# A gated state-space block: the causal depthwise convolution as a narrow product over tap and channel, on shifted copies of its input fetched through DRAM

**Trace summary.** The page is one execution under the profiler, slowest core; times in us unless marked ns, Lnnn a source line. Parts: engine busy times, 40 slices in busy tenths (PEclk is TensorE's granted clock), DMA queues, the critical chain, the costliest instruction groups (busy, mean ns, idle before and its releaser), DMA issues.

```text
span 3696.6 us, 60353 instructions
## 1 busy us (share of the span) xinstructions
PE 3111.3 (84%) x18424; PEld 2016.5 (55%) x18424; DVE 3452.3 (93%) x2706; ACT 2865.2 (78%) x6127; POOL 3239.0 (88%) x1668
## 2 busy tenths in 40 slices
PE   7788888888888888888888888888888888888866
PEld 4555555555555555555555555555555555555534
DVE  0699999999999999999999999999999999999997
ACT  6777777787777787777787777787777787778766
POOL 0689998999999998998999999998998999989996
PEclk9999999999999999999999999999999999999987
DMA  4233333333333333333333333333333333333331
GB/s 169 101 112 118 124 124 117 124 124 113 126 122 116 125 124 111 125 123 116 124 122 114 125 121 118 125 124 112 124 124 117 124 126 111 129 108 122 120 122 64
DMA packets 203847, 442.80 MB, mean 120 GB/s; under 512 B 18721, under 2 KB 106017, under 8 KB 203522
## 3 DMA queue, kind: packets, MB, share of 16 engines
q1 hardware_dynamic: 203522, 438.75, 34.9%
HBM read 353.62 MB, written 85.07 MB: 119 GB/s over the span
## 4 chain that ended last, share of the span: by engine, by line
POOL 54%; issue 26%; DVE 12%; PE 4%; ACT 2%; POOLq 1%; DMA 1%; SPq 0%; DVEq 0%; ACTq 0%
POOL h L888 38%; POOL dbu L897 9%; DVE h L781 5%; POOL dtx L903 4%; DVE ps_dbu L771 2%; DVE h L794 2%; POOL x_res L919 2%; DVE h L808 2%; PE ps_cvdt L433 1%; ACT dec L677 1%; POOLq L240 1%; PE ps_zo L513 1%; PE ps_in L419 1%; PE ps_sum L499 1%; PE ps_in L446 0%
## 5 line engine op out<-in xcount | busy, mean ns | idle before, releaser
L888 POOL TENSOR_TENSOR h<-h,c_bc 128x1024 f32<-128x1024 f32 x1024 | 2408.6, 2359 | 317.1 <-DVE h L794 256.5
L677 ACT ACTIVATE dec<-rep,a_neg 128x256 f32<-128x256 f32 x3072 | 1282.8, 495 | 249.4 <-DVE h L781 247.9
L781 DVE TENSOR_TENSOR_SCAN h<-dec,ps_dbu 128x1024 f32<-128x1024 f32 x512 | 1168.3, 2282 | 27.8
L499 PE MATMUL ps_sum<-h,fold 128*32 128x256 f32 x8192 | 668.1, 398 | 499.3 <-POOL h L888 494.3
L771 DVE TENSOR_TENSOR ps_dbu<-rep,ps_b 128x1024 f32<-128x1024 f32 x768 | 943.8, 1229 | 33.1 <-DMA rep<-dtx_rows 2.8
L690 ACT ACTIVATE ps_dbu<-rep,a_neg 128x256 f32<-128x256 f32 x1024 | 447.3, 468 | 397.7 <-DVE h L794 396.5
L499 PEld LDWEIGHTS ps_sum<-h,fold 128*32 128x32 f32 x8192 | 162.5, 109 | 889.4 <-POOL h L888 797.7
L794 DVE TENSOR_TENSOR_SCAN h<-dec,ps_dbu 128x512 f32<-128x512 f32 x512 | 595.4, 1204 | 14.7 <-issue 1.1
L897 POOL TENSOR_TENSOR dbu<-rep,b_bc 128x1024 f32<-128x1024 f32 x256 | 605.9, 2367 | 1.7 <-DMA b_bc<-bc_rows 1.7
L808 DVE TENSOR_TENSOR_SCAN h<-ps_dbu,dbu 128x512 f32<-128x512 f32 x512 | 592.8, 1199 | 5.0 <-ACT ps_dbu L690 5.0
L482 PE MATMUL ps_zo<-xz,w_in 128*128 128x256 f32 x2048 | 535.8, 407 | 40.8 <-issue 23.9
(11 more groups left out here) (80 smaller groups left out, 2003.2 us busy)
## 6 DMA issues: line engine op xcount, KB each, us to landing
rep<-dtx_rows SPq DMA_DIRECT2D x512, 512.0 KB, 4.3
dtx_rows<-dtx SPq DMA_DIRECT2D x512, 128.0 KB
x_ln<-x SPq DMA_DIRECT2D x32, 512.0 KB, 6.4
c_bc<-bc_rows SPq DMA_DIRECT2D x128, 128.0 KB, 4.3
x_res<-x SPq DMA_DIRECT2D x32, 512.0 KB, 7.7
gate<-gate_rows SPq DMA_DIRECT2D x32, 512.0 KB, 5.5
out<-x_res SPq DMA_DIRECT2D x32, 512.0 KB, 5.9
w_in<-in_wt SPq DMA_DIRECT2D x2, 2048.0 KB, 16.0
```

Of the source, the lines that this page charges most:

```text
L499: last = nc.tensor.matmul(ps_y[j * CB:(j + 1) * CB, a * T:(a + 1) * T], fold[:, :], h[:, i % NH, j, :], start=False, stop=(n == QN - 1))
L677: last = nc.scalar.activation(dec[:, n, j, :], rep[:, k, 0, j, :], ACT.Exp, scale=a_neg[:, 2 * m + k, j, n:n + 1])
L781: v.tensor_tensor_scan(h[:, n, :, :].rearrange("p c t -> p (c t)"), dec[:, n, :, :].rearrange("p c t -> p (c t)"), ps_dbu[:, :], 0.0, ALU. ...
L888: nc.gpsimd.tensor_tensor(hb, hb, c_bc[:, n, :][:, None, :].to_broadcast([P, NB, T]), ALU.mult).then_inc(s_hc, 1)
```

**Timings so far.**

| | before |
|---|---|
| median of 3 runs | 3696.65 us (3694.91 to 3697.75) |
| the profiled execution's own time | 3698.47 us |
| its span in the trace | 3696.6 us |
| DVE busy | 3452.3 us, 93% |
| POOL busy | 3239.0 us, 88% |
| PE busy | 3111.3 us, 84% |
| ACT busy | 2865.2 us, 78% |
| mean granted TensorE clock | 0.972 |
| DMA | 442.80 MB, 34.9% of 16 engines on the main queue |

**Reference program.**

```python
ada = silu(c) @ ada_w.T + ada_b
shift, scale, gate = split(ada, 3, axis=1)
xn = layernorm(x) * (1 + scale[:, None]) + shift[:, None]
x_in, z = split(xn @ in_proj_w.T, 2, axis=-1)
u = silu(depthwise_causal_conv4(x_in, conv_w) + conv_b)     # per channel, over positions
dt_r, B, C = split(u @ x_proj_w.T, [64, 80], axis=-1)
dt = softplus(dt_r @ dt_proj_w.T + dt_proj_b)
A = -exp(A_log)
# over the positions t:
h = h * exp(dt_t[:, :, None] * A) + (dt_t * u_t)[:, :, None] * B_t[:, None, :]
y_t = einsum('bdn,bn->bd', h, C_t)
y = (y + u * D_param) * silu(z)
out = x + gate[:, None] * (y @ out_proj_w.T)
```

**Modification.** The transposed projection of the input, xs, is stored to a DRAM buffer (one transfer), and four transfers bring it back as xsh: tap j of 32 channels lies on the partitions 32 j to 32 j + 31, read j columns further on, and the four blocks of 32 channels lie side by side in the free dimension. A product with a 128x32 matrix of taps then sums the four taps of 32 channels at once; eight such products make a step's convolution, each into 32 of the 128 partitions of PSUM. The diagonal tap matrices that ACT made are replaced by a single multiplication on POOL. The convolution of a step moves from behind the sums 5 and 6 of one step to behind sum 1 of the next step, ahead of the input projection there; in the steps that fill the pipeline it stands behind that projection. ACT writes the next xs when the store has read the last one.

```diff
...
@@ -43,7 +43,7 @@
     RB = xproj_wt.shape[2]
     R = dt_wt.shape[0]
     N = (RB - R) // 2
-    TAPS = conv_w.shape[2]
+    TAPS = P // CB
     KC = c_t.shape[0]
     BG = 2
     G = B // BG
@@ -59,11 +59,13 @@
     ND = QN - 1
     FAR = 1e30
     HALO = TAPS - 1
+    ROW = 2 * BG * (HALO + S)
     EPS = 1e-5
 
     bc_dram = nc.dram_tensor("bc_rows", (2, 2 * N, T), F32, kind="Internal").ap()
     dtx_dram = nc.dram_tensor("dtx_rows", (4, 2, 2, CB, NB, T), F32, kind="Internal").ap()
     gate_dram = nc.dram_tensor("gate_rows", (B, D), F32, kind="Internal").ap()
+    xs_dram = nc.dram_tensor("xs_rows", (2, Q, CB, 2 * BG * (HALO + S)), F32, kind="Internal").ap()
     x_g = x.rearrange("(g b) t d -> g t b d", b=BG)
     out_g = out.rearrange("(g b) t d -> g t b d", b=BG)
@@ -81,7 +83,7 @@
         w_x = sb("w_x", [P, NC, RB])
         w_dt = sb("w_dt", [P, DI])
         a_neg = sb("a_neg", [P, NC, NB, QN])
-        cw = sb("cw", [P, NC, TAPS])
+        cw = sb("cw", [P, NC, Q])
         cb = sb("cb", [P, NC])
         dpar = sb("dpar", [P, NC])
         lng = sb("lng", [P, KD])
@@ -90,7 +92,8 @@
         ident = sb("ident", [P, P])
         fold = sb("fold", [P, CB])
         pick = sb("pick", [P, QN, P])
-        taps = sb("taps", [P, NC, TAPS, P])
+        eye4 = sb("eye4", [P, CB])
+        taps = sb("taps", [P, NC, Q, CB])
         diag_d = sb("diag_d", [P, NC, P])
         eps_t = sb("eps_t", [P, 1])
         mod_a = sb("mod_a", [P, KD, B])
@@ -106,6 +109,7 @@
         xn = sb("xn", [P, KD, T])
         xz = sb("xz", [P, 2, KD, T])
         xs = sb("xs", [P, 2, BG, HALO + S])
+        xsh = sb("xsh", [P, Q, 2, BG, HALO + S])
         u = sb("u", [P, 2, NC, T])
         xdbl = sb("xdbl", [P, 2, T])
...
@@ -249,6 +255,9 @@
         def begins(g):
             return isinstance(g, int) and g == 0
 
+        def filling(g):
+            return isinstance(g, int) and g < 0
+
         def item(g, par, m, k, operation, *more):
 
             gk, park, mk = later(g, par, m, k)
@@ -329,11 +338,26 @@
                 eng.dma_start(rep[:, k, w, :, :].rearrange("p c t -> p (c t)"),
                               rows).then_inc((s_rep_dt, s_rep_x)[w][k], 16)
 
+            def store_conv_input(g, par, m):
+                M = NP * g + m
+                need(eng, s_xs, M + 1)
+                eng.dma_start(xs_dram[m % 2].rearrange("a c f -> (a c) f"),
+                              xs[:, :, :, :].rearrange("p a b t -> p (a b t)")).then_inc(s_xst, 16)
+
+            def load_shifted(g, par, m):
+
+                M = NP * g + m
+                need(eng, s_cv, M)
+                need(eng, s_xst, 16 * M + 16)
+                for j in range(TAPS):
+                    eng.dma_start(xsh[j * CB:(j + 1) * CB, :, :, :, :].rearrange("p q a b t -> p q (a b t)")[:, :, 0:ROW - j],
+                                  xs_dram[m % 2][:, :, j:ROW].rearrange("q c f -> c q f")).then_inc(s_xsh, 16)
+
             gate_g = gate_dram.rearrange("(g b) d -> g (b d)", b=BG)
 
             eng.dma_start(cond, c_t.rearrange("k p b -> p k b")).then_inc(s_cond, 16)
             load_x(0)
-            small = [(ident[:, :], eye), (a_neg[:, :, :], a_log), (cw[:, :, :], conv_w), (cb[:, :], conv_b),
+            small = [(ident[:, :], eye), (a_neg[:, :, :], a_log), (cw[:, :, :], conv_w), (eye4[:, :], eye_taps), (cb[:, :], conv_b),
                      (dpar[:, :], d_param), (lng[:, :], ln_g), (lnb[:, :], ln_b), (adb[:, :], ada_b_col)]
             assert len(small) == SMALL
             for dst, src in small:
@@ -366,6 +390,7 @@
                     load_residual(g, par)
                 item(g, par, m, 1, spread, 0, 0)
                 item(g, par, m, 1, spread, 0, 1)
+                item(g, par, m, 7, store_conv_input)
                 if m == 3 and exists(g + 1):
                     load_b(g + 1, 1 - par)
                     load_c(g + 1, 1 - par, 0)
@@ -376,6 +401,7 @@
                     load_x(g + 3)
                 if m == 2 and exists(g + 1):
                     store_c(g + 1, 1 - par)
+                item(g, par, m, 7, load_shifted)
                 item(g, par, m, 2, store_dtx, 1)
                 item(g, par, m, 2, store_dtx, 0)
                 if m == 0 and exists(g - 2):
@@ -421,20 +447,20 @@
                 if a == 1:
                     last.then_inc(s_xin, 1)
 
-            def convolve(g, par, m, a):
+            def convolve(g, par, m):
+
                 M = NP * g + m
-                if begins(g) and m == 0 and a == 0:
+                if begins(g) and m == 0:
                     pe.wait_ge(s_mod, 2)
-                if a == 0:
-                    need(pe, s_xs, M + 1)
-                    need(pe, s_u, 2 * M)
-                    need(pe, s_dt, all_of(M - 4, NP * G))
-                for j in range(TAPS):
-                    last = nc.tensor.matmul(ps_cv[:, a * T:(a + 1) * T].rearrange("p (b t) -> p b t", b=BG),
-                                            taps[:, 2 * m + a, j, :], xs[:, a, :, j:j + S],
-                                            start=(j == 0), stop=(j == TAPS - 1))
-                if a == 1:
-                    last.then_inc(s_cv, 1)
+                need(pe, s_xsh, 16 * TAPS * (M + 1))
+                need(pe, s_u, 2 * M)
+                need(pe, s_dt, all_of(M - 4, NP * G))
+                for a in (0, 1):
+                    for q in range(Q):
+                        last = nc.tensor.matmul(
+                            ps_cv[q * CB:(q + 1) * CB, a * T:(a + 1) * T].rearrange("p (b t) -> p b t", b=BG),
+                            taps[:, 2 * m + a, q, :], xsh[:, q, a, :, 0:S], start=True, stop=True)
+                last.then_inc(s_cv, 1)
 
             def x_proj(g, par, half):
                 if begins(g) and half == 0:
@@ -539,9 +565,13 @@
                 item(g, par, m, 0, sum_states, 0)
                 item(g, par, m, 0, in_proj_z, 1)
                 item(g, par, m, 0, sum_states, 1)
+                if not filling(g):
+                    item(g, par, m, 6, convolve)
                 item(g, par, m, 7, in_proj_x, 0)
                 item(g, par, m, 0, sum_states, 2)
                 item(g, par, m, 7, in_proj_x, 1)
+                if filling(g):
+                    item(g, par, m, 6, convolve)
                 item(g, par, m, 2, dt_proj)
                 item(g, par, m, 0, sum_states, 3)
                 if exists(g - 1):
@@ -553,13 +583,11 @@
                 if m == 3 and exists(g + 1):
                     spread_b(g + 1, 1 - par, 0)
                 item(g, par, m, 0, sum_states, 5)
-                item(g, par, m, 7, convolve, 0)
                 if m == 0 and exists(g + 2):
                     transposes(g + 2, 0)
                 if m == 1 and exists(g + 1):
                     x_proj(g + 1, 1 - par, 0)
                 item(g, par, m, 0, sum_states, 6)
-                item(g, par, m, 7, convolve, 1)
                 if m == 1 and exists(g + 1):
                     x_proj(g + 1, 1 - par, 1)
                 if m == 3 and exists(g + 1):
@@ -629,7 +657,7 @@
             def conv_input(g, par, m):
                 M = NP * g + m
                 need(act, s_xin, M + 1)
-                need(act, s_cv, M)
+                need(act, s_xst, 16 * M)
                 nc.scalar.activation(xs[:, :, :, HALO:HALO + S],
                                      ps_in[:, :].rearrange("p (a b t) -> p a b t", a=2, b=BG),
                                      ACT.Copy).then_inc(s_xs, 1)
@@ -702,10 +730,6 @@
             act.wait_ge(s_eps, 1)
             mean_of(0)
             rstd_of(0)
-            for e in range(NC):
-                for j in range(TAPS):
-                    last = nc.scalar.activation(taps[:, e, j, :], ident[:, :], ACT.Copy, scale=cw[:, e, j:j + 1])
-            last.then_inc(s_taps, 1)
             for e in range(NC):
                 last = nc.scalar.activation(diag_d[:, e, :], ident[:, :], ACT.Copy, scale=dpar[:, e:e + 1])
             last.then_inc(s_taps, 1)
@@ -730,11 +754,14 @@
                 item(g, par, m, 0, decays, 1, 1)
                 item(g, par, m, 0, last_decays, 0)
                 item(g, par, m, 0, decays, 1, 2)
+                if filling(g):
+                    item(g, par, m, 7, conv_input)
                 nc.scalar.preload_act_table_set("silu_and_others")
                 item(g, par, m, 6, silu_u)
                 item(g, par, m, 0, silu_z)
                 nc.scalar.preload_act_table_set("natural_log_exp_and_others")
-                item(g, par, m, 7, conv_input)
+                if not filling(g):
+                    item(g, par, m, 7, conv_input)
                 item(g, par, m, 2, softplus)
                 item(g, par, m, 1, decays, 0, 0)
                 item(g, par, m, 0, last_decays, 1)
@@ -920,6 +947,12 @@
                                         x_res[:, par, b, half * HD:(half + 1) * HD], gated[:, half, :],
                                         ALU.add).then_inc(s_res, 1)
 
+            pool.wait_ge(s_small, 16 * SMALL)
```

(14 more changed lines are left out.)

**Estimate beforehand.** The prediction took VectorE to set the pace, with TensorE's work counting only where VectorE waits for it. Its terms, -9 + 17 + 2, gave about +10 us: 3706 us, in a range of 3688 to 3734.

**Effect.** The edit cost 2.2% of the run time.

The kernel after takes 3776.23 us (3768.38 to 3787.29, 4 runs) against 3695.78 us of before (3692.84 to 3697.75, 4 runs): a ratio of 1.0221, with a 95% interval of 1.0193 to 1.0248. It is 80 us slower; the forecast was 3706 us, in a range up to 3734.

The account below looks back on a forecast made before the run.

Parts of the forecast that it names:

- The added traffic stays hidden: Shifted loads behind the spreads: landings of 4 to 6 us fit before the convolution, and the added 170 MB should stay hidden.
- The new convolution ahead of the input projection lengthens a wait once per loop iteration, +17 us: Loop starts, where TensorE starts late: waits for the input projection grow by 1.3 us in 13 iterations, +17 us.
- A lighter TensorE removes VectorE's wait for the state sums, -9 us: Once a group, VectorE's 0.28 us wait for the state sums vanishes, 32 times, -9 us.
- TensorE sheds about 350 us, off the path: Convolution on TensorE: about 350 us of work goes, nearly all off the path because TensorE has slack in most steps.
- The fill costs 0 to 8 us: In the fill, a store and a load per step replace 2.7 us of products: 0 to +8 us, an estimate.
- On the other side, 3672 us: Group ends: transposes and sums 2 to 4 us earlier, softplus waits vanish, about 3672 us; chance of faster 0.17.
- VectorE's time outside its work is nearly all the fill: Whole kernel: VectorE is busy for 3452.3 of 3696.6 us, nearly all the rest being the fill.

**Why the prediction was wrong.**

The main cause of the 80 us is a transfer that the change does not touch. SyncE issues all transfers in one order. At the border of two groups the last two loads of the rows of C go out behind the four new shifted loads, and so they land late: GpSimd waits for them 30 times, 121.9 us in all, where it did not wait before. The wait passes through TensorE's order to the input projection, to softplus and to VectorE, which sets the pace; its waits for softplus in the middle of the run rose from 14.7 to 68.2 us. At most of these places TensorE's clock falls behind the wait and draws it out. With the transfers left out the kernel took 3688.09 us. With a second buffer for the rows of C, so that they could be loaded early, and every transfer kept, it took 3698.60 us. With the transfers alone added to the old wide products it took 3789.01 us; 44 of those 93 us came by another way, longer idle time of TensorE at the loop starts.

The queue order is the part that decides. With the shifted loads moved behind the loads of C, GpSimd's waits for them fell to 2.5 us. The Trainium skill, in "DMA: Bandwidth & Descriptors", section "Queues, rings and completion order", states that each DMA engine takes the descriptors of a ring in the order in which they were put there. The 121.9 us that became 2.5 us by a change of order alone agree with it. At the border compared in the first point below, most of the lateness is there already when the loads are issued.

Point by point:

- **"The added traffic stays hidden."** This is the step that failed. The prediction compared the landing of the new loads with their own consumer, and that came out nearly so: they landed after 7.2 us in the median and not after 4 to 6, and over the whole span the convolution waits 30.7 us for them, half of it in the first 200 us. It did not ask what stands behind them in the queue, and how much slack that has. At one border of each kernel, from the issue of the spreads to that of the loads of C it was 6.5 us before and 10.4 us after. GpSimd took those rows up without a wait before, and after it waited for them 4 us each time.
- **"The new convolution ahead of the input projection lengthens a wait once per loop iteration, +17 us."** Wrong in sign. With the transfers left out and the convolution at the new place, all waits for softplus after the fill are gone, 14.7 us before and none then. The start of a loop iteration in TensorE, where 3.3 to 3.8 us were idle before, shows no such gap in that kernel.
- **"A lighter TensorE removes VectorE's wait for the state sums, -9 us."** Right: without the transfers these waits between 200 and 3600 us fell from 8.7 to 0.5 us. With them 6.5 us remained.
- **"TensorE sheds about 350 us, off the path."** The convolution shed 384 us (519.5 to 135.8). TensorE's busy time fell by 152 us only, since the granted clock fell from 0.972 to 0.887 and other products took longer: the z half of the projection went from 535.8 to 654.9 us. That this is off the path holds: at the same clock of 0.887 the kernel without the transfers took 3688.09 us, less than before. It holds only as long as no late transfer is passed on through TensorE, as the clock below shows.
- **"The fill costs 0 to 8 us."** A little more: the first input term of the scans starts 9.6 us later.
- **"On the other side, 3672 us."** Its mechanism is real, its size was too large: without the transfers the gain was 8 us and not 24. VectorE's waits for softplus in the middle were 14.7 us in all, less than the 7.1 us per 1000 us of the stretch that was read, and its busy time rose by 9 us.
- **"VectorE's time outside its work is nearly all the fill."** Half of it is. Of the 244 us in which it was not busy before, 121 lie in the first 200 us and 97 between 200 and 3600 us, only some 23 of these in waits for softplus and for the state sums. The outcome did not hang on this.

TensorE's clock makes the late rows dearer. Between 200 and 3600 us of the kernel after, GpSimd waits for the rows of C at 29 borders of groups, 115.0 us in all, and VectorE's waits for softplus behind them are 65.5 us. At nine borders the eight products of the input projection that follow GpSimd's wait took 1.99 us, as they do at the full clock; VectorE lost nothing where GpSimd waited for up to 3.03 us, and beyond that about 3.1 us less than GpSimd had waited: 5.2 us at all nine. At the other 20 the eight products took 2.8 to 3.8 us, and VectorE lost 60.3 us. At the dearest border TensorE had been idle for 3.92 us, the granted clock in the 5 us that followed was 0.50, the lower of its two levels, 1.2 GHz, and 5.00 us of GpSimd became 4.88 us of VectorE; at a border with the clock at 1.00, 4.73 us became 1.66 us.

An estimate from the nine, each wait of GpSimd less 3.1 us, gives some 27 us for all 29 borders at the full clock, so that about 38 of the 65.5 us need the low clock as well as the late rows. No kernel was run that keeps the clock up. The lighter TensorE is not needed for this: with the old wide products and the added transfers, at a mean clock of 0.961, the eight products took 3.0 to 3.8 us at 17 of the 18 borders away from the loop starts. And without the transfers the low mean clock of 0.887 cost nothing.

**What to carry to other kernels.**

A new transfer has to be judged by the transfers behind it in its queue as much as by its own reader: list what is issued next, and how long its reader can wait. If a load has little slack because its buffer comes free late, a second buffer for the small tile (4 KB a partition here) is worth more than a new order, which only passed the lateness on to the new loads (3891 us against 3699 us with the second buffer). And work taken from an engine that does not set the pace was worth 0.2% here: 8 us, where the waits for it had been 23 us in the middle of the run and the work taken off 384 us.

**What the runs showed of the hardware that was not expected.**

- The issue of a transfer is not of fixed cost. The two loads of C took 1.21 us to issue before, and 2.49 us behind the shifted loads; the four stores ahead of them took 3.65 us, of which 1.4 us is a wait for GpSimd, and 5.96 us.
- At the start of eleven of twelve loop iterations TensorE was idle for 3.3 to 3.8 us in the kernel before, with nothing or a long finished release shown as the cause. With the wide products and the added transfers this idle time was 6.0 to 7.6 us, eleven times 74.0 us in all. With the narrow products it was gone. Why it grows with the traffic stays open.
- Narrow products side by side: 16 passes with 128x32 weights took 1.06 us a step, where 16 with 128x128 weights took 4.06 us (519.5 / 128).
